# Adjacency attention on one core: another order of weight loads and products in the opening, the values' bound by another formula, and another order of scores in the last block

### What is the reference?

```python
# N = 4096 rows, D = 512, float32; h = relu(layernorm(x))
q = h @ Wq.T + bq
k = key @ Wk.T + bk
v = value @ Wv.T + bv
scores = einsum('nd,md->nm', q, k) / N ** 0.5
s = scores * adj
s = where(abs(s) < 1e-05, -1e9, s)
out = x + (softmax(s, axis=-1) @ v) @ Wm.T + bm
```

### What does the change do?

- SyncE loads Wq and Wk in quarters, a pair at a time, and all of Wm between the third pair and the fourth; Wv and the biases follow.
- TensorE makes A first, quarter by quarter over all four banks, with the transposes of Wm (now in banks 4 to 7) ahead of the last quarter; then C, then the rows.
- The bound of the values is now a sum of squares: five chunks by VectorE as the largest value squared times D, three chunks by ScalarE as sums of squares, added by one matmul with `ones`.
- ScalarE loads the square root ahead, squares and scales A before C, and does the first rows and the key squares at other places; VectorE follows this order.
- The transfer that transposes the first rows is issued ahead of key loads 4 and 5.
- In the last block the scores are issued ahead of their steps (`LAST`), and `finish(B - 1, 0)` goes one step later there. The rows of pair 2 are made two steps sooner.

```diff
 SyncE
             for t in range(DT):
-                sp.dma_start(wm_sb[:, t, :], Wm[t * P:(t + 1) * P, :]).then_inc(s_wmt[t], 16)
+                if t == DT - 1:
+                    for m in range(DT):
+                        sp.dma_start(wm_sb[:, m, :], Wm[m * P:(m + 1) * P, :]).then_inc(s_wmt[m], 16)
+                sp.dma_start(wq_sb[:, t, :], wq_p[:, t, :]).then_inc(s_wqk[t], 16)
+                sp.dma_start(wk_sb[:, t, :], wk_p[:, t, :]).then_inc(s_wqk[t], 16)
...
-            sp.dma_start(wq_sb, Wq.rearrange("(p t) n -> p t n", p=P)).then_inc(s_wq, 16)
-            sp.dma_start(wk_sb, Wk.rearrange("(p t) n -> p t n", p=P)).then_inc(s_wk, 16)
...
             load_key(3)
+            transpose_h(0)
             load_key(4)
             load_key(5)
             sp.wait_ge(s_rows_ps, 3)
             sp.wait_ge(s_asq, DT)
+            sp.wait_ge(s_csq, DT)
             load_kjob(kjob_tile(2), 2)
-            transpose_h(0)
 TensorE
+            def wqk_products(j):
+                pe.wait_ge(s_wqk[j], 32)
+                for e in range(DT):
+                    last = nc.tensor.matmul(bank[e][:, :], wq_sb[:, j, e * P:(e + 1) * P], wk_sb[:, j, :],
+                                            start=(j == 0), stop=(j == DT - 1))
+                    if j == DT - 1:
+                        last.then_inc(s_a_ps, 1)
+
+            for j in range(DT - 1):
+                wqk_products(j)
...
-                    last = nc.tensor.transpose(bank[i][:, j * P:(j + 1) * P], wm_sb[:, j, i * P:(i + 1) * P], ident)
+                    last = nc.tensor.transpose(bank[4 + i][:, j * P:(j + 1) * P], wm_sb[:, j, i * P:(i + 1) * P], ident)
...
+            wqk_products(DT - 1)
...
             for d in range(DT):
+                if d == 2:
+                    pe.wait_ge(s_asq, DT)
+                    nc.tensor.matmul(bank[7][:, 0:DT], ones, sq_sums[:, 1, :], start=True, stop=True).then_inc(s_fro_ps, 1)
+                if d == 3:
+                    pe.wait_ge(s_fro, 1)
...
-            pe.wait_ge(s_vcol, 1)
-            nc.tensor.matmul(bank[7][0:1, 0:P], top_col[:, 0:1], ident, start=True, stop=True).then_inc(s_vcolT, 1)
...
-            pe.wait_ge(s_vrow, 1)
-            nc.tensor.matmul(bank[7][:, 256:257], ones[0:1, :], top_row[:, 0:1], start=True, stop=True
-                             ).then_inc(s_vall, 1)
...
+            pe.wait_ge(s_vstat, 1)
+            pe.wait_ge(s_vsq, len(VAL_SQ))
+            nc.tensor.matmul(bank[3][:, 0:8], ones, val_sq[:, :], start=True, stop=True).then_inc(s_vall, 1)
...
+            IN_TURN = [(s,) for s in range(8)]
+            LAST = [(0, 1), (2,), (3,), (4, 5), (6,), (7,), (), ()]
...
-                        scores(B, step)
+                        for s in (LAST if B == NB - 1 else IN_TURN)[step]:
+                            scores(B, s)
 ScalarE
+            for i in range(DT):
+                square_weight(0, i, 1, s_a_ps, s_asq)
+            value_squares(0)
+            square_weight(4, 0, 0, s_c_ps, s_csq)
+            square_weight(4, 1, 0, s_c_ps, s_csq)
+            scale_weights(0, a_pair, 1, 1, sc_a, s_ahi)
+            square_weight(4, 2, 0, s_c_ps, s_csq)
+            square_weight(4, 3, 0, s_c_ps, s_csq)
+            scale_weights(4, c_pair, 0, 2, sc_c, s_chi)
...
-            square_weights(0, 1, s_a_ps, s_asq)
+            value_squares(1)
+            value_squares(2)
+            act.wait_ge(s_vtot, 1)
+            nc.scalar.activation(sc_val[:, 0:1], val_total[:, 1:2], ACT.Sqrt).then_inc(s_vroot, 1)
             key_squares(0)
-            key_squares(1)
-            relu(0)
-            key_squares(2)
             v_rows_hi(0)
             v_rows_hi(1)
-            scale_weights(0, a_pair, 1, sc_a, s_ahi)
+            key_squares(1)
...
+                if i == 0:
+                    act.wait_ge(s_bound, 1)
+                    nc.scalar.activation(sc_q[:, 0:1], bound_sq[:, 0:1], ACT.Sqrt).then_inc(s_root, 1)
+                    act.wait_ge(s_vsq, len(VAL_SQ))
+                    relu(0)
+                if i in (1, 2, 4, 7, 8, 9):
+                    key_squares((0, 2, 3, 0, 4, 0, 0, 5, 6, 7)[i])
 VectorE
             v_rows_lo(0)
-            dve.wait_ge(s_fro, 2)
+            dve.wait_ge(s_fro_ps, 3)
+            nc.vector.tensor_reduce(fro_sq[:, 2:3], bank[0][:, 0:DT], axis=AX.X, op=ALU.add).then_inc(s_fro, 1)
+            v_rows_lo(1)
+            row_scales(0)
+            dve.wait_ge(s_fro, 3)
...
-            v_rows_lo(1)
-            h_lo(0)
...
+                if i == 0:
+                    dve.wait_ge(s_rows_ps, 3)
+                    nc.vector.tensor_copy(out_bias, bank[1][:, :]).then_inc(s_rows, 1)
+                    h_lo(0)
...
-                        finish(B - 1, 0)
+                        if B != NB - 1:
+                            finish(B - 1, 0)
...
+                        if B == NB - 1:
+                            finish(B - 1, 0)
```

More of the change, by code:

```diff
@@ L85, in adjacency_attention @@
         squares = kib(48, 2)
+        val_squares = kib(182, 8)
         v_raw = [kib(88, 32, "p (t n) -> p t n", t=GT), kib(56, 32, "p (t n) -> p t n", t=GT)]
@@ L135, in adjacency_attention @@
         key_sq = sb("key_sq", [P, 8])
-        top_col = sb("top_col", [P, 1])
-        top_row = sb("top_row", [1, 1])
+        val_sq = sb("val_sq", [P, 8])
+        val_total = sb("val_total", [P, 2])
         key_total = sb("key_total", [P, 2])
@@ L170, in adjacency_attention @@
         O_BANK = 3
-        s_wv, s_wq, s_wk, s_b, s_bm = (sem(n) for n in ("s_wv", "s_wq", "s_wk", "s_b", "s_bm"))
+        s_wv, s_b, s_bm = (sem(n) for n in ("s_wv", "s_b", "s_bm"))
+        s_wqk = [sem(f"s_wqk{t}") for t in range(DT)]
         s_wmt = [sem(f"s_wmt{t}") for t in range(DT)]
@@ L199, in adjacency_attention @@
         s_vtop = sem("s_vtop")
-        s_vcol = sem("s_vcol")
-        s_vcolT = sem("s_vcolT")
-        s_vrow = sem("s_vrow")
+        s_vsq = sem("s_vsq")
+        s_vstat = sem("s_vstat")
         s_vall = sem("s_vall")
-        s_vread = sem("s_vread")
+        s_vtot = sem("s_vtot")
+        s_vroot = sem("s_vroot")
         s_vscale = sem("s_vscale")
@@ L293, in adjacency_attention @@
         V_EARLY = NT - 8
-        KEY_TOP = (2, 9)
+        VAL_MAX, VAL_SQ = (0, 2, 3, 4, 5), (1, 6, 7)
+        KEY_TOP = (3, 10)
         KEY_SUM_BANK = (0, 3)
@@ L572, in _ @@
                 last.then_inc(s_c_ps, 1)
[L574 to L585, removed]
@@ L587, in _ @@
             pe.wait_ge(s_rep, 3)
-            pe.wait_ge(s_clo, DT)
+            pe.wait_ge(s_alo, DT)
             for f in range(DT):
                 for j in range(DT):
-                    nc.tensor.matmul(bank[6][:, f:f + 1], wk_sb[:, j, f * P:(f + 1) * P], b_cols[:, 0, j:j + 1],
+                    nc.tensor.matmul(bank[1][:, f:f + 1], wk_sb[:, j, f * P:(f + 1) * P], b_cols[:, 0, j:j + 1],
                                      start=(j == 0), stop=(j == DT - 1))
-            for j in range(DT):
-                last = nc.tensor.matmul(bank[6][:, DT:DT + 1], b_rep[:, 0, j, :], b_cols[:, 1, j:j + 1],
-                                        start=(j == 0), stop=(j == DT - 1))
@@ L596, in _ @@
-            last.then_inc(s_rows_ps, 1)
-            pe.wait_ge(s_vcol, 1)
-            nc.tensor.matmul(bank[7][0:1, 0:P], top_col[:, 0:1], ident, start=True, stop=True).then_inc(s_vcolT, 1)
[L599 to L602, removed]
-            pe.wait_ge(s_vrow, 1)
-            nc.tensor.matmul(bank[7][:, 256:257], ones[0:1, :], top_row[:, 0:1], start=True, stop=True
-                             ).then_inc(s_vall, 1)
@@ L606, in _ @@
[L606 to L609, removed]
+                if f == 0:
+                    pe.wait_ge(s_csq, DT)
+                    nc.tensor.matmul(bank[0][:, 0:DT], ones, sq_sums[:, 0, :], start=True, stop=True).then_inc(s_fro_ps, 1)
+                if f == DT - 1:
+                    for j in range(DT):
+                        last = nc.tensor.matmul(bank[1][:, DT:DT + 1], b_rep[:, 0, j, :], b_cols[:, 1, j:j + 1],
+                                                start=(j == 0), stop=(j == DT - 1))
+                    last.then_inc(s_rows_ps, 1)
@@ L611, in v_transpose @@
+                last = nc.tensor.matmul(bank[2][:, :], b_rep[:, 1, f, :], wq_sb[:, f, :],
+                                        start=(f == 0), stop=(f == DT - 1))
+            last.then_inc(s_rows_ps, 1)
+            pe.wait_ge(s_vstat, 1)
+            pe.wait_ge(s_vsq, len(VAL_SQ))
+            nc.tensor.matmul(bank[3][:, 0:8], ones, val_sq[:, :], start=True, stop=True).then_inc(s_vall, 1)
             def v_transpose(i):
@@ L614, in v_transpose @@
                     pe.wait_ge(s_val[4], 16)
-                    if i == 0:
-                        pe.wait_ge(s_rows, 4)
+                    pe.wait_ge(s_clo, DT)
                 else:
@@ L628, in v_product @@
                 pe.wait_ge(s_vTlo, i + 1)
[L629 to L632, removed]
                 if i >= 2:
@@ L654, in turn_keys @@
```

(133 more changed lines are left out.)

7 lines of the change are left out of this document (2 added, 5 removed).

### What does the profiler show before the change?

The page is one execution under the profiler, slowest core; times in us unless marked ns, Lnnn a source line. Parts: engine busy times, 40 slices in busy tenths (PEclk is TensorE's granted clock), DMA queues, the critical chain, the costliest instruction groups (busy, mean ns, idle before and its releaser), DMA issues.

```text
span 1515.4 us, 19347 instructions
## 1 busy us (share of the span) xinstructions
PE 1488.8 (98%) x7254; PEld 723.5 (48%) x7254; DVE 1136.0 (75%) x1915; ACT 697.0 (46%) x869; POOL 118.3 (8%) x103
## 2 busy tenths in 40 slices
PE   8999999999999999999999899999999999999998
PEld 3565545454555545455554344444444444444443
DVE  5767887888778788877877467777777777777774
ACT  3677454555455455545554343333333333333332
POOL 0033001000000100100010000111111100001110
PEclk9999999999999999999999999999999999999999
DMA  9754367675977667596767988666676666666644
GB/s 353 221 184 141 94 138 186 174 183 152 221 174 162 185 176 180 155 219 179 161 168 175 314 229 229 172 169 174 176 177 177 177 178 177 168 173 170 178 125 111
DMA packets 396544, 274.97 MB, mean 181 GB/s; under 512 B 334753, under 2 KB 334753, under 8 KB 396194
## 3 DMA queue, kind: packets, MB, share of 16 engines
q1 hardware_dynamic: 396450, 273.73, 68.7%
HBM read 147.86 MB, written 42.99 MB: 126 GB/s over the span
## 4 chain that ended last, share of the span: by engine, by line
PE 88%; DVE 4%; DMA 3%; issue 2%; ACT 2%; SPq 1%; DVEq 0%; ACTq 0%
PE bank L750 42%; PE bank L692 36%; PE bank L645 5%; PE bank L638 2%; DMA arena<-arena 1%; PE bank L570 1%; DMA arena<-k_scr 1%; PE bank L583 1%; SPq L423 1%; DMA arena<-in_L_gnn_Wv_dram 1%; DVE arena L1087 0%; ACT arena L812 0%; DVE arena L1298 0%; PE bank L600 0%; DVE arena L1093 0%
## 5 line engine op out<-in xcount | busy, mean ns | idle before, releaser
L750 PE MATMUL bank<-arena 128*128 128x512 f16 x3072 | 704.8, 380 | 3.1 <-DMA arena<-arena 3.1
L692 PE MATMUL bank<-arena 128*128 128x512 f16 x2688 | 624.3, 380 | 5.6 <-DMA arena<-k_scr 4.7
L750 PEld LDWEIGHTS bank<-arena 128*128 128x128 f16 x3072 | 300.8, 98 | 367.1 <-DMA arena<-arena 4.0
L692 PEld LDWEIGHTS bank<-arena 128*128 128x128 f16 x2688 | 262.8, 98 | 319.3 <-DVE arena L1283 6.1
L947 ACT ACTIVATE arena<-arena 128x1024 f32<-128x1024 f32 x128 | 134.9, 1054 | 407.7 <-DVE arena L1298 407.7
L955 ACT ACTIVATE arena<-arena,neg_max 128x2048 f32<-128x2048 f32 x64 | 128.0, 2000 | 132.5 <-DVE neg_max L1317 132.5
L1298 DVE SCALAR_TENSOR_TENSOR arena<-arena,c_all 128x1024 f32<-128x1024 f32 x128 | 166.8, 1303 | 19.6 <-DVE arena L1283 3.6
L1310 DVE CUSTOM_DVE_ANT_0 arena<-arena 128x1024 f32<-128x1024 f32 x128 | 158.5, 1238 | 18.4
L1325 DVE SCALAR_TENSOR_TENSOR arena<-arena 128x1024 f16<-128x1024 f32 x128 | 155.6, 1216 | 5.6 <-ACT arena L969 5.6
L1271 DVE SCALAR_TENSOR_TENSOR arena<-bank,inv_qk,arena 128x512 f32<-128x512 f32 x64 | 48.0, 750 | 137.7 <-PE bank L692 137.7
L969 ACT ACTIVATE arena<-arena 128x1024 f16<-128x1024 f32 x128 | 134.1, 1048 | 9.1 <-DMA arena<-arena 7.9
(11 more groups left out here) (163 smaller groups left out, 909.7 us busy)
## 6 DMA issues: line engine op xcount, KB each, us to landing
arena<-in_adj_dram SPq DMA_DIRECT2D x64, 1024.0 KB, 6.2
q_scr<-arena SPq DMA_DIRECT2D x16, 896.0 KB, 5.8
arena<-q_scr SPq DMA_DIRECT2D x16, 896.0 KB, 5.6
arena<-in_L_gnn_value_dram SPq DMA_DIRECT2D x8, 1024.0 KB, 14.6
arena<-in_x_dram SPq DMA_DIRECT2D x16, 512.0 KB, 4.8
arena<-in_L_gnn_key_dram SPq DMA_DIRECT2D x8, 1024.0 KB, 6.2
arena<-in_L_gnn_key_dram SPq DMA_DIRECT2D x32, 256.0 KB, 4.0
o_scr<-arena SPq DMA_DIRECT2D x32, 256.0 KB, 3.3
```

Source lines behind the costliest of these rows:

```text
L692: ins = nc.tensor.matmul(bank[target][:, :], q7[b % 2][:, hq, qo, f * P:(f + 1) * P], k7[u][:, :, ko, hk, f, :], start=(first and i == 0), ...
L750: last = nc.tensor.matmul(bank[O_BANK + r][:, :], pT[j % 2][:, hp, q % 2 * 4 + k, :], v16[:, t, hv, :], start=(t == 0 and i == 0), stop=(t ...
```

### What were the times without the change?

| what | value |
|---|---|
| time, median of 3 (lowest to highest) | 1520.09 us (1520.02 to 1520.39) |
| time of the profiled execution | 1517.16 us |
| span of the profiled execution | 1515.4 us |
| TensorE busy | 1488.8 us, 98% |
| VectorE busy | 1136.0 us, 75% |
| ScalarE busy | 697.0 us, 46% |
| GpSimd busy | 118.3 us, 8% |
| share of TensorE in the chain that ended last | 88% |
| mean granted TensorE clock | 0.994 |

### Faster or slower?

Run time stayed within half a per cent, down by 0.18%.

| what | before | changed |
|---|---|---|
| time, median of 11 | 1520.01 us | 1516.38 us |
| lowest to highest | 1517.27 to 1521.66 us | 1514.02 to 1518.89 us |
| ratio to before, 95% interval | 1 | 0.9982 [0.9974, 0.9990] |
| time of the profiled execution | 1517.16 us | 1518.89 us |
| span of the profiled execution | 1515.4 us | 1517.1 us |

The kernel became 3.6 us faster, 0.18%, where 8.5 us were forecast. The profiled execution of the changed kernel happens to be the slowest of its eleven, 2.5 us over their median, and that of before lies 2.9 us under its own: the two spans stand in the wrong order, and only stages can be compared in them.

The account below looks back on a forecast made before the run. TensorE, busy 98% of the span, was taken as the bound, so only its idle time and slow stretches could be won. 1520.1 less 6.5 (opening) and 2 (last block) gave 1511.6 us, range 1508.5 to 1515.5.

Parts of the forecast that it names:

- 2 us from the last block: Last block: with the last scores two weighings ahead, a 3.06 us wait goes and about 1 us of waits comes, leaving about 2 us.
- both weight products end at 36 us: Opening: quarters of Wq and Wk start the first product at about 4.5 us, so both weight products end 5 us sooner.
- the first value product starts at 53.4 us: Opening: the values' bound through one matmul instead of two is ready about 3 us sooner; first value product 4.5 us sooner, from 57.92.
- Together about 6.5 us: Opening: 4.5 us at the first value product, plus the 1.52 us key-sum wait and most of the 1.03 us transposed-rows wait.
- the 3.06 us wait for transposed probabilities: Last block: TensorE's wait, claimed to go with the last scores two weighings ahead, each weighing 2.59 us.
- about 1 us comes back between scores that run ahead: Last block: products run back to back then wait about 1 us for VectorE's sums.
- The forecast's own counter-case: Early tiles and last block: VectorE's chain, with ScalarE's key squares, holds TensorE and advanced scores stall; 1520 us; within 0.2%: 0.06.
- The 8 us: Counter-case's size: gain given back by TensorE held through the early tiles and advanced scores stalling in the last block.

### Why was the prediction wrong?

Forecast were 1511.6 us (1508.5 to 1515.5): 6.5 us from the opening and 2 us from the last block. Measured were 1516.38 us against 1520.01.

**Main cause.** The opening's gain is lost again at the second key sum and the key tiles behind it, about 98 us into the span. The change moved ScalarE's squares of key chunk 5 from value tile 4, where ScalarE has idle time, to value tile 7, behind the first projection and its outputs. There ScalarE works without a gap (from 78.94 to about 101.4 us), so these 1.9 us push back the squares of chunk 7, which the sum needs last, from 94.36 to 96.35 us, and TensorE stood 2.8 us for the sum in place of 0.9. The load of chunk 7 goes into the buffer of chunk 5, so it was issued at 89.5 us where the kernel before issued it at 77.6; with the two transfers behind it in SyncE's program it came right ahead of the next key tiles, which landed 8.6 and 9.2 us after their issue in place of 2.7 and 3.4, and TensorE stood another 1.7 us. Behind the two waits it worked at a low clock, for 2.75 us more. With those squares alone put back to tile 4 the changed kernel took 1509.31 us, 7.1 us less (ratio to before 0.9935 against 0.9982). The split into the three parts is read from two traces, one with the late squares (the changed kernel with its last block in the order of before) and one with them put back.

**The opening up to the first projection: right, where the clock fell late.** The sum said that both weight products end at 36 us in place of 41.07 (measured 36.83, and 37.61 in the execution that follows), that the first value product starts at 53.4 us, and that 6.5 us are won in all. In the execution with the last block put back and the opening as changed, the first value product started at 54.02 us and the first projection at 69.60, where they had been at 57.92 and 75.97: 6.4 us. In the changed kernel's own trace the first value product came at 57.93, no sooner than before, and the lead at the projection was 2.5 us, so that how much of the forecast shows here depends on the clock of the execution. The step that failed is the sentence "Together about 6.5 us", which carried this lead to the end. By the first scores of block 0 only 1.0 us of the 6.4 was left (148.16 against 149.12).

**The clock among the bias rows: not in the sum as a risk.** Among or right behind the products of one column the granted clock falls to 0.5, that is to 1.2 GHz, in four of the five executions traced with the changed opening and these products; in the kernel before it was 0.66 over 45 to 50 us. In one execution it fell at about 40 us, and the first value product came at 57.93; in others at about 45 us (54.0), in one not at all (52.4), with the same instructions. The order of narrow and wide products does not decide it: with the narrow ones all ahead, the time stayed at 1516.2 us. With 96 columns in place of one the clock stayed at 1.00 in both executions traced, and the kernel took 1514.03 us; as one execution with narrow products kept its clock too, the width as the cause is likely but not shown by the traces. The Trainium skill, page "TensorE: Matmul & The Clock Gate", section "What's actually happening", says that throttled is the default state, that activity releases it, and that the number of slow products at a kernel's start differs from run to run of the same kernel. The traces here agree that the spread is one of executions (57.93, 54.02 and 52.41 us with the same instructions), though this drop lies some 40 us behind the start.

**Block 0: missed.** The rows of pair 2, made two steps sooner, stand ahead of a sum that TensorE needs: 2.98 us of wait, where before it had waited 2.38 us for the transposed rows instead. With the changed opening block 0 took 69.3 to 70.0 us up to the product behind its last projection, before 67.96. With the squares of chunk 5 sooner and the rows later again it took 67.93, but the time (1508.45 us, ratio 0.9935 as without) does not resolve this.

**The last block: right in the main, a little small.** Forecast were 2 us: the 3.06 us wait for transposed probabilities goes, about 1 us comes back between scores that run ahead. The wait fell to 0.4 us and a stall of 1.15 us came, but for a copy of ScalarE and not for a sum of VectorE, as forecast. With the last block alone put back the kernel took 1520.63 us, ratio 1.0005 [0.9996, 1.0014]. This part is worth 3.5 to 4.2 us by the times and 2.3 to 2.8 by the traces; why the times show more is open. It is the whole of what was measured: the rest of the change, opening and early rows, is worth nothing that the times can show.

**The forecast's own counter-case.** It named key squares on ScalarE among the things that might hold TensorE "through the early tiles". The engine was right, the place was not: no early value tile waited for them, but the second key sum did, and behind it the key tiles. The 8 us were not given back in the last block, which gained.

### What carries over to other kernels?

When a change moves work on an engine that is not the bottleneck, ask two things. Is the new place inside a stretch where that engine has no gap? Then everything behind it there comes later by the length of the work (here 1.9 us). And which buffer does the work free? The load into it moves too, with every transfer behind it in the queue's program, and may meet other loads that someone waits for. Both can show two stages later than the edit. A lead that is won early counts only once each later meeting point of the engines has been seen to move with it; list those points and their starts in both traces. One profiled execution can be several microseconds off the median, so compare stages, and judge a difference of a few tenths of a per cent by the times.

### What did the runs show of the hardware?

- The same instruction stream had its clock drop at about 40 us, at about 45 us or not at all, worth up to 5.5 us of the time to the first value product (57.93, 54.02, 52.41 us).
- Eight instructions of 128x96 took 1.03 us and eight of 128x1 0.95 us at full clock: 96 columns cost a twelfth more than one. The clock stayed at 1.00 in both executions traced with 96 columns and in one of five with one column.
- Around two waits of 2.8 and 1.7 us with some 0.6 us of work between them, the last ending at 101.12 us, TensorE's granted clock was 0.50 from 100 to 105 us; the slow products cost 2.75 us, more than half as much as the waits.
- Two loads of key tiles, 256 KB each, landed 8.6 and 9.2 us after their issue when 2.4 MB of other transfers had been issued 1.9 to 0.9 us ahead of the first of them, and 2.7 and 3.4 us after it when only a store of 0.9 MB had been issued, 3.4 us ahead.
